# A normed block of polynomial attention, gated FFN and ternary FFN on eight cores: float16 halves for the s-products, transposes of the quantized products by DMA, new orders of work

**Trace summary.** One profiled execution on the slowest core, in us unless ns is written; L12 is line 12 of the kernel. 1 busy time (PEld: TensorE's weight loads), 2 busy tenths in 40 slices (PEclk: granted clock), 3 DMA queues, 4 the chain that ended last, 5 costly groups with the idle time before them and its releaser, 6 DMA issues.

```text
span 91.9 us, 1326 instructions; the slowest of 8 cores (88.2 to 91.9 us)
## 1 busy us (share of the span) xinstructions
PE 86.5 (94%) x487; PEld 54.5 (59%) x487; DVE 67.8 (74%) x138; ACT 55.9 (61%) x74; POOL 1.4 (2%) x7
## 2 busy tenths in 40 slices
PE   4999399999999999999999999999999999999980
PEld 1346288884488888888899343454434744455560
DVE  5476686999981487299979896499997697985350
ACT  6011946919905978978770999699874778106000
POOL 0000000000000000100010000100000000000000
PEclk9999999888888888888888888899999999999999
DMA  1979999999999999999999999983000000000032
GB/s 41 253 175 326 317 332 317 309 327 324 318 334 333 345 311 331 335 339 296 312 353 321 310 328 352 263 292 134 3 0 0 0 0 0 0 0 7 0 142 87
DMA packets 6934, 19.68 MB, mean 214 GB/s; under 512 B 592, under 2 KB 976, under 8 KB 6928
## 3 DMA queue, kind: packets, MB, share of 16 engines
q1 hardware_dynamic: 6928, 19.60, 66.7%
HBM read 19.08 MB, written 0.52 MB: 213 GB/s over the span
## 4 chain that ended last, share of the span: by engine, by line
PE 85%; DMA 9%; SPq 2%; DVE 1%; issue 0%
PE bank L876 34%; PE bank L924 15%; PE bank L906 14%; PE bank L941 11%; DMA w_s_raw<-in_w_s 9%; PE bank L962 5%; PE bank L857 4%; PE bank L951 1%; SPq L426 1%; PE bank L848 1%; DVE x_normed L815 1%; SPq L392 0%; SPq L427 0%
## 5 line engine op out<-in xcount | busy, mean ns | idle before, releaser
L876 PE MATMUL bank<-xT_split,w_up_split 128*128 128x256 f16 (+1 forms) x240 | 31.4, 303 | 0.0
L876 PEld LDWEIGHTS bank<-xT_split,w_up_split 128*128 128x128 f16 (+1 forms) x240 | 26.4, 111 | 5.4 <-issue 0.4
L487 ACT ACTIVATE w_up_split<-w_raw 128x1024 f16<-128x1024 f32 (+1 forms) x10 | 10.2, 1031 | 9.1 <-DMA w_raw<-in_w_f 5.0
L663 DVE SCALAR_TENSOR_TENSOR w_up_split<-w_raw,w_up_split 128x1024 f16<-128x1024 f32 (+1 forms) x10 | 11.8, 1193 | 4.5 <-ACT w_up_split L487 4.5
L924 PE MATMUL bank<-w_down_raw,term 128*128 128x512 f32 x28 | 14.7, 671 | 0.0
L906 PE MATMUL bank<-w_down_raw,h_split 128*128 128x512 f16 (+1 forms) x60 | 13.4, 379 | 0.0
L941 PE MATMUL bank<-w_bit,xqT 128*128 128x512 bf16 (+1 forms) x48 | 10.5, 376 | 0.0
L516 ACT ACTIVATE dump<-w_bit 128x2752 int8<-128x2752 f32 x4 | 10.0, 2489 | 0.5 <-issue 0.5
L906 PEld LDWEIGHTS bank<-w_down_raw,h_split 128*128 128x128 f16 (+1 forms) x60 | 5.8, 97 | 7.0 <-issue 0.6
L924 PEld LDWEIGHTS bank<-w_down_raw,term 128*128 128x128 f32 x28 | 5.8, 213 | 6.0 <-issue 5.8
L941 PEld LDWEIGHTS bank<-w_bit,xqT 128*128 128x128 bf16 x48 | 4.9, 102 | 6.3 <-issue 3.8
(11 more groups left out here) (84 smaller groups left out, 81.7 us busy)
## 6 DMA issues: line engine op xcount, KB each, us to landing
w_raw<-in_w_f SPq DMA_DIRECT2D x9, 512.0 KB, 13.1
w_bit<-in_w_bg SPq DMA_DIRECT2D x4, 688.0 KB, 20.2
w_bit<-in_w_bu SPq DMA_DIRECT2D x4, 688.0 KB, 22.8
w_down_raw<-in_w_down SPq DMA_DIRECT2D x3, 768.0 KB, 16.9
w_down_raw<-in_w_poly SPq DMA_DIRECT2D x3, 512.0 KB, 14.8
w_raw<-in_w_bd SPq DMA_DIRECT2D x1, 1280.0 KB, 26.3
w_raw<-in_w_bd SPq DMA_DIRECT2D x1, 768.0 KB, 26.3
xin<-in_x SPq DMA_DIRECT2D x2, 256.0 KB, 3.0
```

Of the source, the lines that this page charges most:

```text
L487: nc.scalar.mul(SPLIT[:, r % RING, 0, 0:cols], RAW_words[:, 512 * (1 + 2 * j):512 * (1 + 2 * j) + cols], WS).then_inc(w_hi, 1)
L663: nc.vector.scalar_tensor_tensor(SPLIT[:, r % RING, 1, 0:cols], RAW_words[:, 512 * (1 + 2 * j):512 * (1 + 2 * j) + cols], WS, SPLIT[:, r % ...
L876: ins = nc.tensor.matmul(to, SPLIT[:, r % RING, wp, o:o + n], xT[:, xp, k, :], start=(k == 0 and wp == xp), stop=(k == KC - 1 and wp == 1))
```

**Starting point.**

| what | value |
|---|---|
| time, median of 3 runs | 99.07 us (94.27, 99.07, 99.43) |
| profiled execution: its own time | 93.66 us |
| span of its slowest core; all cores | 91.9 us; 88.2 to 91.9 us |
| PE busy, share of the span | 86.5 us, 94% |
| DVE busy, share of the span | 67.8 us, 74% |
| ACT busy, share of the span | 55.9 us, 61% |
| granted TensorE clock, 14 to 24 us / 24 to 60 us / from 66 us | 0.86 / 0.81 / 1.00 |
| weight traffic | 19.68 MB; over by about 62 us |

**Reference program.**

```python
xn = layernorm(x)                                     # x: 2048 tokens x 512
# attention part
approx_up = xn @ up_w.T                               # 512 -> 128
delta = xn @ gate_w.T - local_point                   # 512 -> 128
out = approx_up @ local_approx_output.T
for idx in range(6):                                  # m = idx + 1
    term = exp(log|delta| * m - discount[idx])        # signed for odd m, cut at 2.5 for m > 4
    out += (term * approx_up) @ fuse_weight[:, :, idx].T
out += (silu(xn @ ffn_gate_w.T) * (xn @ ffn_up_w.T)) @ ffn_down_w.T     # 512 -> 1248 -> 512
# ternary part
xq = int4_quant(xn)                                   # by the mean of |xn| of each token
gate, up = xq @ tern(w_gate).T, xq @ tern(w_up).T     # 512 -> 1376, weights -1, 0, 1 times their mean
inter = int8_quant(up * relu(gate) ** 2)              # by the largest magnitude of each token
y = x + out + inter @ tern(w_down).T                  # 1376 -> 512
```

**Modification.**

- The s-products are done as three float16 products. ScalarE (s_hi) and VectorE (s_lo) split the s-weights, in new steps; the load of these weights is issued ahead of the others. There is no float32 copy of the transposed x: ScalarE writes the high half and VectorE the low half straight from PSUM.
- The first polynomial term and delta are made by ScalarE.
- The quantized products are rounded and clipped in two column parts (6 and 5 chunks of 128) for each token tile, and transposed by four DMA transposes instead of 22 on TensorE with ScalarE's copies behind them.
- Two of the three roundings of the last ternary weight move from VectorE to ScalarE.
- TensorE does down 0 and 1 behind all f_tiles; 19 instead of 24 warm-up matmuls run at the start; the other orders are new too.

```diff
+S_HALVES = True
+
+DMA_XQ = False
+DMA_Q8 = True
+
+FIRST_ACT = True
+
+
 RING_ORDER = [("f", 0), ("f", 1), ("f", 2), ("f", 3), ("f", 4), ("f", 5), ("f", 6), ("f", 7), ("f", 8), ("f", 9)]
-ROUND_ACT = []
+ROUND_ACT = [(DOWN, 1), (DOWN, 2)]
 LOW_POOL = []
 LOADS = [
-    ("f", 0), ("s",), ("f", 1), ("d", 0), ("f", 2), ("f", 3), ("d", 1), ("f", 4), ("f", 5), ("f", 6),
-    ("bit", GATE, 0), ("f", 7), ("bit", GATE, 1), ("f", 8), ("bit", GATE, 2), ("bit", GATE, 3), ("f", 9),
-    ("bit", UP, 0), ("bit", UP, 1), ("bit", UP, 2), ("bit", UP, 3), ("bd", 0), ("bd", 1), ("d", 2), ("bd", 2),
-    ("bd", 3), ("d", 3), ("d", 4), ("d", 5), ("d", 6), ("d", 7),
+    ("s",), ("f", 0), ("f", 1), ("f", 2), ("f", 3), ("f", 4), ("f", 5), ("f", 6), ("bit", GATE, 0), ("bit", GATE, 1),
+    ("f", 7), ("f", 8), ("f", 9), ("bit", GATE, 2), ("bit", GATE, 3), ("bit", UP, 0), ("bit", UP, 1), ("bit", UP, 2),
+    ("bit", UP, 3), ("d", 0), ("d", 1), ("d", 2), ("bd", 0), ("bd", 1), ("d", 3), ("d", 4), ("bd", 2), ("bd", 3),
+    ("d", 5), ("d", 6), ("d", 7),
 ]
 PE_ORDER = [
-    ("s_product",), ("f_tile", 0), ("f_tile", 1), ("xq_transposes", 0), ("xq_transposes", 1), ("down", 0),
-    ("down", 1), ("f_tile", 2), ("f_tile", 3), ("f_tile", 4), ("f_tile", 5), ("f_tile", 6), ("f_tile", 7),
-    ("f_tile", 8), ("f_tile", 9), ("down", 2), ("down", 3), ("down", 4), ("bit_pair", 0), ("bit_pair", 1),
-    ("bit_pair", 2), ("down", 5), ("bit_pair", 3), ("down", 6), ("down", 7), ("down", 8), ("bit_pair", 4),
-    ("bit_pair", 5), ("q8_transposes", 0), ("down", 9), ("down", 10), ("down", 11), ("down", 12), ("down", 13),
-    ("down", 14), ("down", 15), ("q8_transposes", 1), ("down", 16), ("bit_down", 0), ("bit_down", 1),
+    ("s_product",), ("f_tile", 0), ("f_tile", 1), ("xq_transposes", 0), ("f_tile", 2), ("xq_transposes", 1),
+    ("f_tile", 3), ("f_tile", 4), ("f_tile", 5), ("f_tile", 6), ("f_tile", 7), ("f_tile", 8), ("f_tile", 9),
+    ("down", 0), ("down", 1), ("down", 2), ("down", 3), ("down", 4), ("bit_pair", 0), ("bit_pair", 1),
+    ("bit_pair", 2), ("down", 5), ("down", 6), ("down", 7), ("down", 8), ("bit_pair", 3), ("bit_pair", 4),
+    ("bit_pair", 5), ("down", 9), ("down", 10), ("down", 11), ("down", 12), ("down", 13), ("down", 14), ("down", 15),
+    ("down", 16), ("bit_down", 0), ("bit_down", 1),
 ]
 ACT_ORDER = [
-    ("root",), ("w_hi", 0), ("x32", 0), ("x32", 1), ("x_abs", 0), ("w_hi", 1), ("w_hi", 2), ("x_abs", 1), ("ratios",),
-    ("w_hi", 3), ("xqT_copy", 0), ("silu_table",), ("silu", 0), ("w_hi", 4), ("w_hi", 5), ("w_hi", 6),
-    ("bit_sum", GATE, 0), ("silu", 1), ("h_hi", 0), ("w_hi", 7), ("w_hi", 8), ("bit_sum", GATE, 1), ("silu", 2),
-    ("h_hi", 1), ("w_hi", 9), ("bit_sum", UP, 0), ("silu", 3), ("h_hi", 2), ("bit_sum", UP, 1), ("silu", 4),
-    ("xqT_copy", 1), ("h_hi", 3), ("bit_sum", DOWN, 0), ("h_hi", 4), ("bit_sum", DOWN, 1), ("bit_sum", DOWN, 2),
-    ("gate_sq", 0), ("d_hi", 0), ("gate_sq", 1), ("gate_sq", 2), ("d_hi", 1), ("d_hi", 2), ("gate_sq", 3),
-    ("q8_rounded", 0), ("d_hi", 3), ("gate_sq", 4), ("gate_sq", 5), ("q8T_copy", 0), ("d_hi", 4), ("q8_rounded", 1),
-    ("q8T_copy", 1),
+    ("root",), ("x_hi", 0), ("s_hi",), ("x_hi", 1), ("w_hi", 0), ("w_hi", 1), ("x_abs", 0), ("x_abs", 1), ("w_hi", 2),
+    ("ratios",), ("first_term",), ("w_hi", 3), ("silu_table",), ("xqT_copy", 0), ("silu", 0), ("w_hi", 4),
+    ("xqT_copy", 1), ("w_hi", 5), ("w_hi", 6), ("silu", 1), ("bit_sum", GATE, 0), ("h_hi", 0), ("w_hi", 7),
+    ("w_hi", 8), ("h_hi", 1), ("w_hi", 9), ("silu", 2), ("bit_sum", GATE, 1), ("h_hi", 2), ("silu", 3),
+    ("bit_sum", UP, 0), ("silu", 4), ("bit_sum", UP, 1), ("h_hi", 3), ("h_hi", 4), ("bit_sum", DOWN, 0), ("d_hi", 0),
+    ("gate_sq", 0), ("gate_sq", 1), ("gate_sq", 2), ("bit_sum", DOWN, 1), ("bit_sum", DOWN, 2), ("q8_rounded", 0, 0),
+    ("d_hi", 1), ("d_hi", 2), ("d_hi", 3), ("gate_sq", 3), ("gate_sq", 4), ("q8_rounded", 0, 1), ("gate_sq", 5),
+    ("d_hi", 4), ("bit_rounded", DOWN, 1), ("bit_rounded", DOWN, 2), ("q8_rounded", 1, 0), ("q8_rounded", 1, 1),
 ]
 DVE_ORDER = [
-    ("stats", 0), ("stats", 1), ("rstd",), ("normed", 0), ("normed", 1), ("expos",), ("w_lo", 0), ("x_hi", 0),
-    ("x_lo", 0), ("x_hi", 1), ("x_lo", 1), ("ident_bf16",), ("first_term",), ("w_lo", 1), ("quant", 0), ("quant", 1),
-    ("term", 1), ("w_lo", 2), ("term", 2), ("term", 3), ("term", 4), ("w_lo", 3), ("term", 5), ("f_product", 0),
-    ("w_lo", 4), ("w_lo", 5), ("w_lo", 6), ("f_product", 1), ("h_lo", 0), ("term", 6), ("w_lo", 7), ("w_lo", 8),
-    ("bit_means", GATE), ("f_product", 2), ("w_lo", 9), ("bit_rounded", GATE, 0), ("bit_rounded", GATE, 1),
-    ("h_lo", 1), ("bit_clipped", GATE, 0), ("h_lo", 2), ("f_product", 3), ("bit_clipped", GATE, 1), ("bit_means", UP),
-    ("bit_rounded", UP, 0), ("f_product", 4), ("bit_clipped", UP, 0), ("bit_rounded", UP, 1), ("bit_clipped", UP, 1),
-    ("h_lo", 3), ("h_lo", 4), ("b_scale", 0), ("bit_means", DOWN), ("bit_rounded", DOWN, 0), ("b_product", 0),
-    ("b_max", 0), ("d_lo", 0), ("b_product", 1), ("b_product", 2), ("b_max", 1), ("b_max", 2), ("q_scale", 0),
-    ("d_lo", 1), ("b_product", 3), ("q8_clipped", 0), ("d_lo", 2), ("b_max", 3), ("d_lo", 3), ("b_product", 4),
-    ("b_scale", 1), ("b_max", 4), ("b_product", 5), ("b_max", 5), ("q_scale", 1), ("d_lo", 4),
-    ("bit_rounded", DOWN, 1), ("q8_clipped", 1), ("bit_clipped", DOWN, 0), ("bit_clipped", DOWN, 1),
-    ("bit_rounded", DOWN, 2), ("bit_clipped", DOWN, 2), ("add_float", 0), ("add_float", 1), ("out_scale", 0),
-    ("add_bit", 0), ("out_scale", 1), ("add_bit", 1), ("add_bit", 2),
+    ("stats", 0), ("stats", 1), ("rstd",), ("normed", 0), ("normed", 1), ("x_lo", 0), ("x_lo", 1), ("expos",),
+    ("w_lo", 0), ("ident_bf16",), ("s_lo",), ("w_lo", 1), ("quant", 0), ("w_lo", 2), ("quant", 1), ("w_lo", 3),
+    ("term", 1), ("term", 2), ("f_product", 0), ("w_lo", 4), ("w_lo", 5), ("term", 3), ("w_lo", 6), ("f_product", 1),
+    ("term", 4), ("term", 5), ("w_lo", 7), ("w_lo", 8), ("h_lo", 0), ("f_product", 2), ("w_lo", 9), ("h_lo", 1),
+    ("term", 6), ("bit_means", GATE), ("bit_rounded", GATE, 0), ("bit_rounded", GATE, 1), ("f_product", 3),
+    ("h_lo", 2), ("f_product", 4), ("bit_clipped", GATE, 0), ("bit_clipped", GATE, 1), ("bit_means", UP),
+    ("bit_rounded", UP, 0), ("bit_clipped", UP, 0), ("bit_rounded", UP, 1), ("bit_clipped", UP, 1), ("b_scale", 0),
+    ("h_lo", 3), ("h_lo", 4), ("d_lo", 0), ("b_product", 0), ("b_max", 0), ("b_product", 1), ("b_max", 1),
+    ("b_product", 2), ("b_max", 2), ("q_scale", 0), ("b_scale", 1), ("bit_means", DOWN), ("bit_rounded", DOWN, 0),
+    ("d_lo", 1), ("d_lo", 2), ("d_lo", 3), ("b_product", 3), ("b_product", 4), ("b_max", 3), ("b_max", 4),
+    ("b_product", 5), ("d_lo", 4), ("b_max", 5), ("q_scale", 1), ("q8_clipped", 0, 0), ("bit_clipped", DOWN, 0),
+    ("q8_clipped", 0, 1), ("q8_clipped", 1, 0), ("q8_clipped", 1, 1), ("bit_clipped", DOWN, 1),
+    ("bit_clipped", DOWN, 2), ("add_float", 0), ("out_scale", 0), ("add_float", 1), ("out_scale", 1), ("add_bit", 0),
+    ("add_bit", 1), ("add_bit", 2),
 ]
...
+        S_SPLIT = sb("w_s_split", [P, 2, 2 * H], F16) if S_HALVES else None
...
+        Q_PARTS = [(0, 6), (6, NI)]
+        NQ = len(Q_PARTS)
+
+        def q_cols(part):
+            return slice(I_CHUNKS[Q_PARTS[part][0]][0], sum(I_CHUNKS[Q_PARTS[part][1] - 1]))
+
...
+            if DMA_Q8:
+                if DMA_XQ:
+                    sp.wait_ge(xqT_ready, 16 * TT)
+                for t in range(TT):
+                    for part, (c0, c1) in enumerate(Q_PARTS):
+                        sp.wait_ge(q8_ready, NQ * t + part + 1)
+                        if t == 0 and part == NQ - 1:
+                            sp.wait_ge(pad_q8_zero, 1)
+                        sp.dma_start_transpose(q8T[:, t, c0:c1, :], q8[:, t, P * c0:P * c1]).then_inc(got_q8T[t][part], 16)
...
+            def first_term_act():
+                act.wait_ge(s_ready, 1)
+                act.wait_ge(expo_ready, 3)
+                scale = WS if S_HALVES else 1.0
+                nc.scalar.mul(t32[:, 0, :], banks[:, 6, 0:TOK], SCALE_T / scale).then_inc(term_ready, 1)
+                nc.scalar.activation(delta[:, :], banks[:, 7, 0:TOK], ACT.Identity, scale=1.0 / scale,
+                                     bias=nlp[:, 0:1]).then_inc(s_used, 1)
+
...
+            def s_hi():
+                act.wait_ge(got_s, 16)
+                nc.scalar.mul(S_SPLIT[:, 0, :], S_RAW[:, :], WS).then_inc(s_high, 1)
...
-            def q8_rounded(t):
-                act.wait_ge(scale_v, SCALE * (t + 1))
-                nc.scalar.mul(q16[:, t, :], prod[:, t, :], qs[:, t:t + 1]).then_inc(q8_round, 1)
-
-            def q8T_copy(t):
-                lo, hi = q8_banks(t)
-                act.wait_ge(q8_tp, t + 1)
-                nc.scalar.copy(q8T[:, t, 0:8, :], lo.rearrange("p (c t) -> p c t", t=P))
-                nc.scalar.copy(q8T[:, t, 8:NI - 1, :], hi[:, 0:(NI - 9) * P].rearrange("p (c t) -> p c t", t=P))
```

(125 more changed lines are left out.)

2 lines of the change are left out of this document (1 added, 1 removed).

**Estimate beforehand.** TensorE's work and any hole in it were taken to bound the kernel from about 11 us on. A 2.2 us loss less a 1.2 us gain, on 99.07 us, gave 100.0 us, range 94.3 to 102.5.

**Outcome.** The kernel now needs 3.2% less time.

The changed kernel took 91.55 us, the median of 4 runs (90.52 to 91.97). The kernel before, with a run more, had a median of 96.67 us (94.17 to 99.43). The ratio is 0.968 (95% interval 0.961 to 0.974), so the changed kernel is 3% faster. The executions of before at 99 us and more are not in that ratio; wherever core by core data was taken, such executions had two or more cores with a mean clock of 0.84.

A forecast was written before the change was run, and what follows sets the result against it.

The forecast's parts named there:

- a loss of 2.2 us at the start: Start of the f_tiles: they would begin near 16.6 instead of 14.4 us, and the total would grow by 2.2 us.
- a gain of 1.2 us at the end: End of the chain: 22 transposes leave TensorE, 0.61 us for each of two groups, 1.2 us saved.
- they only move: The two downs on TensorE: moved with the same work, so no time was counted for them.
- From about 11 us to the end TensorE is never idle for long, so what counts is its work: TensorE from about 11 us on: only its work and any hole in it were taken to set the time.
- The hole in the s-product: s-product on TensorE: low-half matmuls wait for VectorE's s_lo until about 14.6 us, then sixteen matmuls take 2.0 us.
- just in time: Before bit_down: four DMA transposes under 200 KB each land in time if like a 256 KB load, 3.0 us.
- Four of them at some 3 us each, one behind the other: Much slower case at the DMA transposes: they go in series, 104 us; slower as a whole had chance 0.40.
- The base of 99.07 us: Whole kernel before: the time to which the forecast added its sum of +1.0 us.
- the faster case of the prediction: s_lo sooner or clock up longer: 1.2 us of transposes and 0.7 us of s-work gained, 97.0 us; faster 0.18.

**Why the prediction was wrong.**

The prediction was 100.0 us, 94.3 to 102.5, from a loss of 2.2 us at the start and a gain of 1.2 us at the end. Measured were 91.55 us, 3% faster. (Below, a core at full clock is one without a long stretch at a granted clock of 0.81, the downs are the products with the polynomial and FFN down weights, and the pairs are the ternary products of the gate and up sides, which follow the f_tiles and the first downs.)

**The main cause: the two float32 downs were moved, and the prediction priced that at nothing.** It said that they only move and that their work is the same. The work is the same; the place is not. Alone in the kernel before, the move took the median span of cores at full clock from 90.8 to 88.5 us on one chip; the shorter warm-up alone took it to 90.5 us. Both together took it from 91.0 to 89.0 us on another chip, where the whole change gave 88.2: 2.0 us of 2.8. Undone in the changed kernel, with the two loads put back as well, the move brought 97.31 us against 90.60, on chips where the kernel before differed by 0.2 us.

**What the move gives is mostly clock.** This is read from two profiles on two chips, one with only the warm-up shortened and one with the downs moved too; the profile of the move alone caught no core at full clock. In a core at full clock of the first, the f_tiles ended at 44.9 us, and TensorE waited 4.11 us for the load of down 3. Behind the wait the clock from 52 to 56 us was 0.66, downs 3 and 4 (8 matmuls) took 5.40 us, and the pairs started at 55.93 us. Downs 0 and 1 are 3.4 us of work at full clock that can fill that wait. In a core of the second, with them there, the f_tiles ended at 44.5 us, no sooner, as f_tiles now waited for a product of VectorE, and down 3 started when its load had landed, at 50.59 us against 50.69. But the wait ahead of it was 0.90 us and the clock stayed at 1.00. So downs 3 and 4 took 3.70 us, and the pairs started at 54.13 us: 1.7 of these 1.8 us are the clock. Where the downs were put back in the changed kernel, the pairs started 2.5 us later behind a wait of 4.30 us, and their first 24 matmuls took 6.51 instead of 4.82 us. The Trainium skill, "TensorE: Matmul & The Clock Gate", section "What's actually happening", says that the array's clock passes at half rate, 1.2 GHz, once TensorE has been idle. The traces agree: 0.50 behind waits of 2.3 and 4.3 us in the s-product.

**"From about 11 us to the end TensorE is never idle for long, so what counts is its work" was the premise that failed.** It was read from a profile whose slowest core ran at 0.81 from some 16 to 60 us. There TensorE is busy all the time, because it is slow: it reached the pairs at 56.58 us with no wait, so the stretch hid the wait. One execution of the kernel with 19 warm-up matmuls shows both kinds of core. The one at 0.81 from 16 us to the end reached the pairs at 56.52 us, the one at full clock at 55.93 us with 4.11 us of waiting: up to the pairs the lower clock cost 0.6 us. They began bit_down at 89.20 and 82.84 us: in the stretch behind, where TensorE hardly waits, it cost another 5.8 us. So a higher clock gives little where waits take its place, and more where the order of work fills them.

**The hole in the s-product came as forecast, was larger, and cost about 1 us.** TensorE waited for the low half of the s-weights until 14.31 us (forecast 14.6). The 16 matmuls behind it took 3.59 us and not 2.0, because the clock had fallen to 0.50. The f_tiles began at 17.70 us (forecast 16.6, before 14.40). The step that failed is to carry these 2.2 us through to the end: the next thing behind the f_tiles is a load, and TensorE waits for it if it comes early. With the low half made first, the f_tiles began at 15.13 us in the profiled core, but a down then waited 2.2 us for its load. On one chip that kernel began its f_tiles 2.5 us sooner than one with the hole, and the pairs 1.3 us sooner. It took 90.25 us against the changed kernel's 90.60 on another chip. With the s-weights of the kernel before loaded later, its f_tiles began some 5 us later, and the cores' median span was 90.8 us against 92.5. And the changed kernel started the pairs at 54.7 us, the same as the kernel before with moved downs and shorter warm-up on that chip, whose f_tiles began 3 us sooner.

**The transposes by DMA were sized nearly right.** Forecast were 1.2 us. With them back on TensorE, the time from the start of the pairs to the end of bit_down was 1.1 us longer than in the changed kernel. They took 2.6 us each to land, close to the 3.0 us of a 256 KB load that the estimate used. The forecast of "just in time" held too: two of the eight profiled cores waited for them, 0.4 us each. Four of them at some 3 us each, one behind the other, which the prediction priced at 104 us, did not come.

**The base of 99.07 us was the other error.** In every run of the kernel before at 99 us and more whose cores were recorded, two or more cores were at 0.84, and the base stood for that. It makes up 4.9 of the 7.5 us between 99.07 and 91.55: the changed kernel had no core below 0.95. From the 94.2 us of the fastest run of before, the forecast of 1.0 us more would have been 95.2 us, still on the wrong side. The range was wide, but it ended above the time that was measured. So did the faster case of the prediction, with 1.2 and 0.7 us as a net gain; it was given as 97.0 us, and its terms make 97.2.

Not settled: why the changed kernel shows no core at 0.84. Every kernel with a wait of some 2 us or more in the s-product had none (the changed one, that with the transposes back, that with the downs back, and the kernel before with late s-weights), while the kernel before and its edits with other downs or warm-up had some in 45 of 48 executions. But the changed kernel with 0.5 to 0.7 us left of the hole had none either, and with the hole filled two executions of six had some. A hole suffices in the kernel before; it is not shown to be what does it in the changed one. Nor was any other part of the change taken alone (the float16 s-products, the first term and the two roundings on ScalarE, the other new orders). Together with the hole they come to about nothing: the changed kernel is 0.9 us under the kernel before with moved downs and shorter warm-up, and the transposes account for 1.1 us.

**What to carry to other kernels.**

Work that depends on little is worth most where the bottleneck engine would wait, so "it only moves" needs a look at both places, in a core that runs at full clock. Such work need not make anything start sooner: here the load landed at the same time, and the gain was that the clock was still up when it did. Before a delay at the start is added to the total, find the next point where the engine has to wait for something else, here a load; a delay ahead of it is free up to that slack. An engine that is busy throughout at a lowered clock may have long waits at the full one, so take the base and the premises from cores whose clock is the one to be forecast.

**What the runs showed of the hardware.**

- In the executions with cores at 0.84, these came always as a pair of neighbours (0 and 1, 2 and 3 and so on), and in 37 of 47 executions one pair of a die was not limited with the other: with 19 warm-up matmuls the profiled execution had cores 0 and 1 at 0.841 and 0.840 (spans 96.8 and 97.8 us) and the other six at 0.962 to 0.981 (90.4 to 92.1 us). With the downs moved too, core 0 was at 0.81 from 16 us to the end. The Trainium skill, "TensorE: Matmul & The Clock Gate", section "Seeing it yourself", tells of a peak-current limit that takes the whole die to 13/16 when three of its cores run dense matmuls. The level agrees (13/16 is 0.8125); the whole die does not, and the measurement decides.
- Eight cores ran dense float16 matmuls from 24 to 45 us at a clock of 1.00 in the changed kernel, so the load alone does not bring 0.81.
- In one execution two cores differed early on: with s_lo first, core 0, with waits of 1.0 and 0.7 us in the s-product, had a mean clock of 1.00, while core 3, with waits of 1.0 and 0.5 us there, was at 0.50 from 12 to 14 us.
- The same four DMA transposes (128 x 768 and 128 x 640 elements of 2 bytes) took at most 2.6 us each to land in the changed kernel, and up to 5.4 us with the hole of its s-product filled. No run shows why.
